# A graph layer on one core: nodes laid out by pairs of chunks, small products, last stage in place

**Profiler page.** How to read it: one execution, slowest core, us unless ns; L and a number is a source line. 1 busy time by engine, 2 the same in 40 slices (tenths; PEclk the granted TensorE clock), 3 DMA queues, 4 the chain that set the end, 5 groups by cost and what they waited for, 6 DMA issues and landing times.

```text
span 1491.5 us, 23959 instructions
## 1 busy us (share of the span) xinstructions
PE 1090.8 (73%) x4620; PEld 739.4 (50%) x4620; DVE 935.6 (63%) x3321; ACT 780.3 (52%) x1768; POOL 737.2 (49%) x542
## 2 busy tenths in 40 slices
PE   2266577887887778787788628888859979956665
PEld 1145365666665666565556415555544434434333
DVE  4455467877777777777555317777756767743333
ACT  6755466777777777777522102333315646644443
POOL 4013378888888888888888864555520000000000
PEclk9996657666667675767655569999979989955555
DMA  9999656656566667777554359988840000068888
GB/s 379 416 412 390 195 78 105 117 95 117 95 117 96 117 124 152 131 152 141 96 82 58 18 113 298 298 267 255 241 150 0 0 0 0 0 210 291 289 287 276
DMA packets 167571, 248.20 MB, mean 166 GB/s; under 512 B 75836, under 2 KB 76796, under 8 KB 167548
## 3 DMA queue, kind: packets, MB, share of 16 engines
q1 hardware_dynamic: 99836, 182.02, 39.1%
q0 software_dynamic: 57344, 13.22, 15.8%
q10 hardware_dynamic: 10368, 52.72, 8.7%
HBM read 149.28 MB, written 98.61 MB: 166 GB/s over the span
## 4 chain that ended last, share of the span: by engine, by line
POOL 34%; issue 27%; DMA 17%; PE 13%; DVE 4%; SPq 1%; ACT 1%; POOLq 1%; ACTq 1%; DVEq 0%
POOL edge_sums L475 28%; PE ps L1169 11%; DMA edge_sums<-Z 9%; DMA work<-in_x_dram 8%; POOL work L519 5%; DVE Z L841 2%; SPq L424 1%; DVE Z L543 1%; PE ps L1122 1%; DVE vec L794 1%; ACTq L915 1%; PE ps L1115 0%; ACT Z L877 0%; DVE ps L759 0%; DMA Z<-parked 0%
## 5 line engine op out<-in xcount | busy, mean ns | idle before, releaser
L475 POOL DMA_INDIRECT edge_sums<-Z x392 | 608.6, 1553 | 250.3 <-issue 195.5
L543 DVE TENSOR_SCALAR_CACHE_REDUCE Z<-Z 128x512 bf16<-128x512 int32 (+3 forms) x392 | 305.5, 782 | 0.3
L1044 PE MATMUL ps<-Z 128*128 128x512 bf16 (+3 forms) x392 | 116.4, 419 | 178.5 <-ACT Z L864 145.8
L892 ACT ACTIVATE Z<-work,small 128x64 f32<-128x64 f32 (+1 forms) x654 | 226.4, 440 | 0.0
L759 DVE BATCH_NORM_STATS2 ps<-Z (+2 forms) x294 | 193.4, 689 | 52.6 <-ACT Z L1004 51.8
L1061 PE MATMUL ps<-Z 128*128 128x66 f32 x784 | 222.4, 381 | 4.7 <-ACT Z L871 4.3
L1062 PE MATMUL ps<-Z 66*128 66x66 f32 x784 | 217.4, 374 | 0.0
L1061 PEld LDWEIGHTS ps<-Z 128*128 128x128 f32 x784 | 182.7, 287 | 19.2 <-ACT Z L871 10.2
L1062 PEld LDWEIGHTS ps<-Z 66*128 66x128 f32 x784 | 183.9, 288 | 0.0
L877 ACT COPY Z<-ps 128x264 f32<-128x264 f32 x98 | 37.3, 380 | 261.0 <-DMA edge_sums<-Z 242.7
L1044 PEld LDWEIGHTS ps<-Z 128*128 128x128 bf16 x392 | 46.6, 120 | 252.9 <-issue 188.4
(11 more groups left out here) (99 smaller groups left out, 1487.2 us busy)
## 6 DMA issues: line engine op xcount, KB each, us to landing
edge_sums<-Z ACTq DMA_DIRECT2D x72, 715.0 KB, 19.3
work<-in_x_dram SPq DMA_DIRECT2D x178, 256.0 KB, 3.4
work<-edge_sums SPq DMA_DIRECT2D x101, 260.0 KB, 3.2
out_dram<-Z SPq DMA_DIRECT2D x97, 256.0 KB, 3.1
Z<-in_src_dram SPq DMA_DIRECT2D x48, 512.0 KB
Z<-edge_sums SPq DMA_DIRECT2D x93, 260.0 KB, 3.8
Z<-in_edge_attr_dram SPq DMA_DIRECT2D x49, 256.0 KB
parked<-Z SPq DMA_DIRECT2D x27, 256.0 KB, 2.1
```

The costliest lines, as they stand in the source:

```text
L475: nc.gpsimd.indirect_dma_start(out=tables[t], out_offset=bass.IndirectOffsetOnAxis(ap=target[b][:, j:j + 1], axis=0), in_=rows[b][:, j * L ...
L543: nc.vector.tensor_scalar(sel[h][:, t, t * P:H * P].rearrange("q (i p) -> q i p", p=P), cols[:, j:H * (h + 1), :], srcf[b][:, j:j + 1], 0. ...
L892: ins = nc.scalar.activation(h_tile[b][0:n, g * D:(g + 1) * D], tile[0:n, g * D:(g + 1) * D], ACT.Relu, bias=small[0:n, NSHIFT + b, g:g + ...
L1044: nc.tensor.matmul(ps[:, h, q], high_mid[b][:, j, :], sel[h][:, t, q], start=(t == 0), stop=(t == H - 1))
```

**Old kernel.**

- median of 3 runs (lowest to highest): 1492.95 us (1491.59 to 1495.74)
- profiled execution: time, span: 1493.3 us, 1491.5 us
- TensorE busy: 1090.8 us (73%)
- VectorE busy: 935.6 us (63%)
- ScalarE busy: 780.3 us (52%)
- GpSimd busy: 737.2 us (49%)
- HBM read, written: 149.28 MB, 98.61 MB

**Reference program.**

```python
h = jnp.maximum(_layernorm(x, axis=-1), 0.0)
sums = segment_sum(edge_attr, src, N_NODES); counts = segment_sum(ones, src, N_NODES)
v_e = sums / jnp.maximum(counts, 1.0)[:, None]
comb = jnp.concatenate([h, v_e, global_attr[batch]], axis=1)
out = _batchnorm(relu(comb @ W1 + b1), g1, bt1)
out = _batchnorm(relu(out @ W2 + b2), g2, bt2)
out = _batchnorm(relu(out @ W3 + b3), g3, bt3)
return x + out
```

**Modification.**

- Two chunks that follow each other form a pair; partition p of a pair holds 16 consecutive nodes (4 KB in DRAM). Loads and stores of one chunk take 8 of them, still 2 KB to a partition.
- Layers 2 and 3 take four 64x64 products per pair, with 64 rows of `Z` and one copy of W each; the halves of the two chunks change places in layer 2 and back in layer 3. Three pairs of PSUM banks are used in turn instead of two.
- The last stage goes by pairs: scaling in place in `Z`, turning into four PSUM places of two banks, and `x` loaded into the columns of `Z` that the pair two places before has left; adding and storing in place. Descriptors are 4 KB. Six semaphores count the loads in turn.
- The fold averages mean and variance in one product; five small steps are merged or dropped; scaled weights go from `Wb` to `Wa`.
- TensorE's loops of layers 2 and 3 and of the last stage are written out.

```diff
+            return dram[bass.ds((c - u) * CH, 2 * CH), :].rearrange("(p u g) c -> u p (g c)", p=P, u=2)[u]
+        def pair_of(dram, k):
+            return dram[bass.ds(k * 2 * CH, 2 * CH), :].rearrange("(p g) c -> p (g c)", p=P)
...
+        def x_place(k):
+            if isinstance(k, int) and k < 2:
+                return work[:, 2 * k:2 * k + 2, :].rearrange("p i c -> p (i c)")
+            return Z[:, bass.ds((k - 2) * 2 * COLS, 2 * COLS)]
...
+            def reload_x(k, i, free=True):
+                if free:
+                    sp.wait_ge(zT_ready, k - 1)
+                n, w = added_shape(k)
+                src_ap = pair_of(x, k) if w == 2 * COLS else nodes_of(x, FULL - 1 + k - PAIRS, 0, tail=(k > PAIRS))
+                sp.dma_start(x_place(k)[0:n, 0:w], src_ap).then_inc(x_again[i], 16)
+            def store(k):
+                sp.wait_ge(out_ready, k + 1)
...
+            with sp.Fori(0, (PAIRS - 8) // 6) as k:
+                for i in range(6):
+                    reload_x(6 * k + i + 8, (i + 2) % 6)
+                    store(6 * k + i + 4)
...
-                chain(nc.vector.tensor_copy(v(MEANC), ps[:, 5, 0:1]))
-                chain(nc.vector.tensor_tensor(v(DEV), v(MEAN), v(MEANC), ALU.subtract))
-                chain(nc.vector.tensor_tensor(v(DEV2), v(DEV), v(DEV), ALU.mult))
-                chain(nc.vector.tensor_tensor(v(Q), v(DEV2), v(VAR), ALU.add))
-                dve.wait_ge(fold_pe, 3 * layer + 2)
-                chain(nc.vector.tensor_copy(v(VARC), ps[:, 5, 1:2]))
+                chain(nc.vector.tensor_tensor(v(DEV), v(MEAN), averaged(0), ALU.subtract))
+                chain(nc.vector.scalar_tensor_tensor(out=v(VARC), in0=v(DEV), scalar=v(DEV), in1=averaged(1),
+                                                     op0=ALU.mult, op1=ALU.add))
...
+            def finish(k, bank, i, use):
+                n, w = added_shape(k)
+                dve.wait_ge(x_again[i], 16 * (use + 1))
+                dve.wait_ge(zT_ready, k + 1)
+                o = x_place(k)[0:n, 0:w]
+                turned = ps[:, 2 * bank:2 * bank + 2, :].rearrange("p b n -> p (b n)")[0:n, 0:w]
+                nc.vector.tensor_tensor(o, turned, o, ALU.add).then_inc(out_ready, 1)
...
+            def affine(part):
+                nc.scalar.activation(part, part, ACT.Identity, bias=v(SHIFT3), scale=v(SCALE3)).then_inc(affine_ready, 1)
...
+                def pair_product(k):
+                    c, bank = 2 * k, 2 * (k % 3)
+                    if k >= 3:
+                        pe.wait_ge(done, c - 4)
+                    for rows_of, cols_of, of, to in ((lo, lo, c, bank), (hi, hi, c + 1, bank + 1),
+                                                     (lo, hi, c + 1, bank), (hi, lo, c, bank + 1)):
+                        nc.tensor.matmul(ps[cols_of, to, :], Wa[rows_of, rows_of], Z[rows_of, of * COLS:(of + 1) * COLS],
+                                         start=True, stop=True).then_inc(ready, 1)
...
+            def turn_back(k):
+                bank = k % 4
+                pe.wait_ge(affine_ready, k + 1)
+                if k >= 4:
+                    pe.wait_ge(out_ready, k - 3)
```

More of the change, by code:

```diff
@@ L43, in build_kernel @@
     PAIRS = FULL // 2
-    assert TP * TG == N - FULL * CH and TG % 2 == 0 and FULL * COLS + TCOLS == HALF and FULL % 6 == 1
+    assert TP * TG == N - FULL * CH and TG % 2 == 0 and FULL * COLS + TCOLS == HALF and PAIRS % 12 == 0 and FULL % 2 == 1
     EG = G * P
@@ L147, in wk, with nodes_of @@
             return work[:, i, :]
-        def nodes_of(dram, c, tail=False):
+        def nodes_of(dram, c, u, tail=False):
             if tail:
                 return dram[FULL * CH:N, :].rearrange("(p g) c -> p (g c)", p=TP)
-            return dram[bass.ds(c * CH, CH), :].rearrange("(p g) c -> p (g c)", p=P)
+            if isinstance(c, int) and c == FULL - 1:
+                return dram[c * CH:(c + 1) * CH, :].rearrange("(p g) c -> p (g c)", p=P)
+            return dram[bass.ds((c - u) * CH, 2 * CH), :].rearrange("(p u g) c -> u p (g c)", p=P, u=2)[u]
+        def pair_of(dram, k):
+            return dram[bass.ds(k * 2 * CH, 2 * CH), :].rearrange("(p g) c -> p (g c)", p=P)
         def zc(c, tail=False, n=1):
@@ L159, in staged, with added_shape, averaged @@
             return zc(c + IN_Z // 2)
-        (B1, B2, B3, G1, T1, G2, T2, G3, T3, BIAS1, BIAS2, BIAS3, EPSC, MEAN, VAR, MEANC, DEV, DEV2, Q, VARC, STD,
-         RSTD, SCALE, MS, SHIFT, SCALE3, SHIFT3) = range(27)
+        (B1, B2, B3, G1, T1, G2, T2, G3, T3, BIAS1, BIAS2, BIAS3, EPSC, MEAN, VAR, DEV, VARC, STD,
+         RSTD, SCALE, NEG_SHIFT, SCALE3, MS3, SHIFT3) = range(24)
         def v(i, n=1):
             return vec[:, i:i + n]
+        def added_shape(k):
+            if isinstance(k, int) and k >= PAIRS:
+                return (P, COLS) if k == PAIRS else (TP, TG * D)
+            return P, 2 * COLS
+        def x_place(k):
+            if isinstance(k, int) and k < 2:
+                return work[:, 2 * k:2 * k + 2, :].rearrange("p i c -> p (i c)")
+            return Z[:, bass.ds((k - 2) * 2 * COLS, 2 * COLS)]
+        def averaged(i, n=1):
+            return ps[:, 7, 500 + i:500 + i + n]
         weights_in = sem("weights_in")
@@ L181, in build_kernel @@
         W3_in = sem("W3_in")
-        x_again = [sem(f"x_again{i}") for i in range(3)]
+        x_again = [sem(f"x_again{i}") for i in range(6)]
         out_stored = sem("out_stored")
@@ L231, in build_kernel @@
         out_ready = sem("out_ready")
-        FOLD = [3 + 12 * layer for layer in range(3)]
+        FOLD = [3 + 8 * layer for layer in range(3)]
         MEAN_READY = [f + 1 for f in FOLD]
[L236 to L240, removed]
+        VAR_READY = [f + 3 for f in FOLD]
+        NEG_SHIFT_READY = [f + 6 for f in FOLD]
+        WEIGHTS_READY = [f + 7 for f in FOLD]
+        BIAS_READY = [f + 8 for f in FOLD]
+        SHIFT3_READY = FOLD[2] + 7
         SELS = 2 * H
@@ L286, in load_x @@
                 n, k = (TP, TG) if tail else (P, NG)
-                sp.dma_start(wk(slot)[0:n, 0:k * D], nodes_of(x, c, tail)).then_inc(x_in[slot], 16)
+                sp.dma_start(wk(slot)[0:n, 0:k * D], nodes_of(x, c, slot % 2, tail)).then_inc(x_in[slot], 16)
             def park(c, b, tail=False):
@@ L297, in load_ahead @@
             def load_ahead(c, slot):
-                sp.dma_start(staged(c), nodes_of(x, c)).then_inc(x_in[slot], 16)
+                sp.dma_start(staged(c), nodes_of(x, c, slot % 2)).then_inc(x_in[slot], 16)
             for c in range(4):
@@ L352, in load_sums @@
                     sp.wait_ge(a1_ready, c - 3)
-                sp.dma_start(wk(r), nodes_of(tables[0], c)).then_inc(sums_in[r], 16)
-                sp.dma_start(second(r), nodes_of(tables[1], c)).then_inc(sums_in[r], 16)
+                sp.dma_start(wk(r), nodes_of(tables[0], c, r % 2)).then_inc(sums_in[r], 16)
+                sp.dma_start(second(r), nodes_of(tables[1], c, r % 2)).then_inc(sums_in[r], 16)
             sp.wait_ge(h_ready, NC)
@@ L391, in late_sums @@
                 for t, slot in ((1, s1), (0, s0)):
-                    sp.dma_start(wk(slot)[0:n, 0:k * ROW], nodes_of(tables[t], c, c == FULL)).then_inc(late_sums_in[i], 16)
+                    sp.dma_start(wk(slot)[0:n, 0:k * ROW], nodes_of(tables[t], c, c % 2, c == FULL)).then_inc(late_sums_in[i], 16)
             def late_unpark(i):
@@ L407, in _ @@
             late_sums(4)
-            sp.wait_ge(z1_seen, NC)
+            sp.wait_ge(fold_dve, BIAS_READY[0])
             for h in range(2):
-                sp.dma_start(Wa[h * D:(h + 1) * D, h * D:(h + 1) * D], W3[:, :]).then_inc(W3_in, 16)
-            def reload_x(c, s, free, tail=False):
+                sp.dma_start(Wb[h * D:(h + 1) * D, h * D:(h + 1) * D], W3[:, :]).then_inc(W3_in, 16)
+            def reload_x(k, i, free=True):
                 if free:
-                    sp.wait_ge(out_ready, c - 2)
-                n, k = (TP, TG) if tail else (P, NG)
-                sp.dma_start(wk(s)[0:n, 0:k * D], nodes_of(x, c, tail)).then_inc(x_again[s], 16)
@@ new lines, in store @@
+            def store(k):
+                sp.wait_ge(out_ready, k + 1)
+                n, w = added_shape(k)
+                dst_ap = pair_of(out, k) if w == 2 * COLS else nodes_of(out, FULL - 1 + k - PAIRS, 0, tail=(k > PAIRS))
+                sp.dma_start(dst_ap, x_place(k)[0:n, 0:w]).then_inc(out_stored, 16)
+            for k in range(2):
+                reload_x(k, k, False)
+            for k in range(2, 8):
+                reload_x(k, k % 6)
+                if k >= 4:
+                    store(k - 4)
@@ L440, in _ @@
+            with sp.Fori(0, (PAIRS - 8) // 6) as k:
+                for i in range(6):
+                    reload_x(6 * k + i + 8, (i + 2) % 6)
+                    store(6 * k + i + 4)
+            for k in range((PAIRS - 8) // 6 * 6 + 8, PAIRS + 2):
+                reload_x(k, k % 6)
+                store(k - 4)
```

(112 more changed lines are left out.)

**Estimate beforehand.** The prediction took TensorE to bound layers 2 and 3 and transfers the last stage. It summed 1492.95 - 30 (layers) - 37 (last stage) - 5 (folds) = 1421 us and predicted 1420 us, range 1390 to 1455.

**Effect.** Run time went down by 7.0%.

The changed kernel takes 1389.28 us (median of 4 runs, 1387.0 to 1392.64) against 1492.27 us for the kernel before, timed beside it: ratio 0.9305, 95% interval 0.9287 to 0.9324. Its profiled execution has a span of 1385.9 us, 105.6 us shorter.

A forecast was written before the change was run, and what follows sets the result against it.

The forecast's parts named there:

- That TensorE set the pace of layers 2 and 3: Layers 2 and 3 before the change: TensorE busy 85.45 of 85.50 us, a pair of chunks about 1.74 us.
- That all four products overlap: Layers 2 and 3: a pair's four small products run at once, so TensorE needs about 0.87 us per pair.
- The term for the two layers: Layers 2 and 3: 70 us per layer counted, 15 us saved in each, 30 in both.
- The clock: Layers 2 and 3: TensorE, resting a third of the time, might get half clock, a pair taking 1.74 us again.
- The pace: Layers 2 and 3: with all four products overlapping, VectorE sets 1.29 us per pair, some 65 us per layer.
- The starting point: Layers 2 and 3: the layer before the change taken as 86 us, against some 65 with overlap.
- The last stage: 37 us forecast: Last stage: 50.5 MB need 131 us, with start, drain and gaps 140 instead of 176.50, so 37 us saved.
- a ceiling from the busy share: Last stage: full-use rate by packet size, 312 GB/s near 1.8 KB, 406 at 5.1 KB, 385 estimated for 4 KB.
- six slots instead of three keep transfers waiting: Last stage: more slots for loads keep transfers waiting; no separate time given.
- The folds: 5 us forecast: Folds between layers, 4.8 us: one product's round trip and four small steps go, about 2 us each, 5 in three.

**Why the prediction was wrong.**

It forecast 1420 us with a range of 1390 to 1455; measured were 1389.28 us. The direction held, and the gain was 103 us instead of 73. The forecast took off 30 us for layers 2 and 3, 37 for the last stage and 5 for the folds.

**Main cause of the outcome.** Two things made most of the 103 us. With the products of 128 rows put back alone the kernel took 1443.36 us: the overlap of four 64x64 products is worth 54 us in layers 2 and 3. With everything as changed but only two loads of `x` under way in the last stage it took 1432.0 us: about 43 us (1432.0 less 1389.28), most of the 51.6 us that the last stage gained, hang on more than two loads being under way. No run separates the other 9 us of that stage; larger pieces, worth 3.5 us there with up to five loads under way, can be a part of them. The shorter folds are 5.4 us less in the traces, but the part of the kernel ahead of layer 2, which holds one of them, was not shorter.

**That TensorE set the pace of layers 2 and 3** was right: 1.72 us per pair with 128-row products, in the kernel before and with these products put back.

**That all four products overlap**, which the prediction took as the likeliest case: right. A pair needs 0.86 us at full clock, as long as one product of 128 rows.

**The term for the two layers (15 us each) was too small; 27.3 us came in layer 2 and 26.4 in layer 3.** Of the 12.3 us missing in layer 2, 5 are the clock, 3 the pace and 3.4 the starting point; the last 1 was lost in rounding. Three steps failed.

- *The clock.* The prediction feared that a TensorE with rests would fall to half clock, as the last stage before the change stood at 0.51 with TensorE busy 59% of the time, and took 5 us per layer off for it. In the changed kernel the clock is 1.00 in the steady part of the layer. With the relu made to wait for the statistics TensorE was busy 10.08 of 14 us, 72%, and the clock was 1.00 still. So the clock read in one stage, with short transposes and long waits, did not carry over to another with long products; what sets it stays open here.
- *The pace.* It gave TensorE the pace of VectorE, 1.29 us per pair. But VectorE reads its chunks from `Z` in SBUF and holds none of the PSUM banks that the products use, so TensorE does not wait for it. It waits for ScalarE, which empties the banks: 1.00 us per relu. VectorE trails and ends 10.1 us after the last relu. Its end does set the end of the layer, as forecast, only with a chunk every 0.593 us instead of 0.645: the 1.29 us were read where VectorE began each pair after a wait. The layer from first product to last statistics took 62.1 us, where 65 were counted ahead of the clock. The relu likewise took 1.11 us after a wait, and one came every 1.00 us back to back.
- *The starting point.* The 86 us for the layer before are its products alone; from first product to last statistics it took 89.4.

**The last stage: 37 us forecast, 51.6 measured, and the reason was wrong.** The prediction worked out a ceiling from the busy share: about 1.8 KB a packet, 312 GB/s at full use; 4 KB, 385. From this it took most of the gain from the larger pieces. With the pieces put back to 2 KB and all else as changed, the engines moved 407 GB/s in the middle of the stage and the kernel took 1390.98 us. So the ceiling was no ceiling. What failed is taking a packet's busy time as fixed by its size. The queue of `x` and of the stores (packets, MB, share of 16 engines' time) in the last stage: before, with 2 KB pieces, with two loads under way, and as changed:

```profile
q1 hardware_dynamic: 27760, 50.43, 85.7%
...
q1 hardware_dynamic: 26112, 50.16, 99.7%
...
q1 hardware_dynamic: 14080, 50.16, 84.2%
...
q1 hardware_dynamic: 14080, 50.16, 97.9%
```

Before the change 27760 packets in 85.7% of 16 times 179.0 us are 88 ns each, while with the 2 KB pieces and more loads under way 26112 packets in 99.7% of 16 times 130.9 us are 80 ns each. With 4 KB pieces it is 164 ns at two loads (84.2% of 16 times 171.3 us) and 142 ns in the changed kernel (97.9% of 16 times 127.4 us). What the stage lacked was loads under way. Three of 256 KB gave 282 GB/s before; two of 512 KB gave 293, three 383, four 393. The prediction did say that six slots instead of three keep transfers waiting, which names the cause, but it gave that no time of its own.

That the stage waited for transfers stood in the trace of before:

```profile
DVE Z L841 <- DMA work<-in_x_dram: 99.9, 89, 2.8
```

VectorE waited 99.9 us in 89 places for `x`. This fits a low ceiling as well as too few loads. A hint at which it was lay in the first 112 us of the same trace, where all queues together moved 402 GB/s: there the same queue, with packets of the same 1.8 KB, took 78 ns for each (4464 packets in 19.4% of 16 times 112 us), less than the 88 of the last stage. It is a hint only, as another queue's larger packets ran beside it.

**The folds: 5 us forecast, 5.4 measured.** From the averaging product to the next layer they went from 5.0 to 2.7 us and from 4.8 to 2.7, and to the first scaling of the last stage from 3.55 to 2.5. Right.

What stays open: whether the bytes under way count or the number of loads. Before, three loads of 256 KB gave about what two of 512 KB gave, which speaks for the bytes, but a load of the old size was not tried at a greater depth. Nor was the old last stage itself run with more loads: that it lacked them too rests on its rate, which is near that of two loads.

**What to carry to other kernels.**

When a stage is bound by transfers, ask first whether the queue is ever short of work: divide what is under way by the time from one load's issue to the issue of the load that takes its place. Here 1 MB of loads per 7.0 us, with as much stored, comes to 300 GB/s, and the stage with two loads measured 293, with pieces of 4 KB. After an engine gets faster, look for what holds its output buffers, not for the next busiest engine: an engine that reads a copy elsewhere may trail without slowing the products, and its backlog shows up only at the end of the stage. Durations read where an engine starts after a wait are too long for one that will run back to back.

**What the runs showed of the hardware.**

- Four 64x64 float32 products on 512 columns, two from each half of the rows and with four different streams of columns, take 0.86 us together at full clock: as long as one 128x128 product did.
- The DMA engines moved 407 GB/s with 2 KB pieces and 419 GB/s with 4 KB, both ways together, when up to five loads of 512 KB were under way. With two they moved 293 GB/s over the stage and were shown 84% busy: a busy share that high was no sign of engines near their peak. The Trainium skill, "DMA: Bandwidth & Descriptors", section Bandwidth, has 341 GB/s for a transfer of 1 MB from HBM into SBUF, issued from GpSimd, and 425 for one of 16 MB. No run here changes the size of a single transfer alone. What these runs vary is how many transfers of 512 KB are under way: with two loads, 1 MB, and the stores beside them it was 293 GB/s, with four loads, 2 MB, 393.
- `bn_stats` of 128x512 took 1.29 us for two when started after a wait, and back to back one came every 0.593 us; a relu of 128x1024 from PSUM took 1.11 us after a wait, and back to back one came every 1.00 us.
- TensorE kept the granted clock at 1.00 while its matmuls stood idle 0.36 to 0.42 us of every 1.48 us.
